# An expert for each tile of 128 slots in a mixture-of-experts feed-forward: 61 steps in place of 64

### What does this kernel compute?

```python
gate = jax.nn.softmax(flat_x @ w_gate.T, axis=-1)
topk_scores, topk_idx = jax.lax.top_k(gate, TOP_K)              # TOP_K = 2
cw = (jax.nn.one_hot(topk_idx, N_EXPERTS) * topk_scores[..., None]).sum(axis=1)
h = jax.nn.gelu(jnp.einsum('td,edh->teh', flat_x, W1) + b1, approximate=False)
y = jnp.einsum('teh,ehd->ted', h, W2) + b2                      # d = 256, h = 1024
out = jnp.einsum('ted,te->td', y, cw)                           # added to the input
```

### What was edited?

Each expert's share is now padded to a multiple of 128 slots, so that the two tiles of a step may belong to different experts, and 61 steps hold all slots. The first product, the activation and the bias of the second product go tile by tile, each with its own expert's number; the second product already went tile by tile, and now takes each tile's own number. NT is odd now, so the step that is left over stands behind the loop. Some small buffers are placed into others that are no longer used.

```diff
-NT = 2 * TILES // SUB + E - 1
+NT = -(-(2 * TILES + E - 1) // SUB)
...
-        t_exp = sb("t_exp", [P, NT])
-        t_expi = sb("t_expi", [P, NT], I32)
-        sid = sb("sid", [P, COLS], I32)
-        meta_cw = sb("meta_cw", [P, COLS])
+        t_exp = P12_sb[:, 0:COLS]
+        t_expi = P12_sb[:, P:P + COLS].bitcast(I32)
+        sid = sb("sid", [P, P], I32)
+        meta_cw = basis_sb[:, 0:COLS]
...
             def gelu(k, first):
-                e = act.value_load(t_expi[0:1, bass.ds(k, 1)], min_val=0, max_val=E - 1)
+                ex = [act.value_load(t_expi[0:1, bass.ds(k * SUB + u, 1)], min_val=0, max_val=E - 1) for u in range(SUB)]
...
                     for c in range(2):
-                        nc.scalar.activation(hg[q][:, 256 * c:256 * (c + 1)], bank(2 + q, 256, 256 * c), ACT.Gelu,
-                                             bias=b1_sb[:, bass.ds(e * FCH + (2 * q + c), 1)],
-                                             scale=1.0 / (WSCALE * XSCALE)).then_inc(S["gelu_done"], 1)
+                        for u in range(SUB):
+                            last = nc.scalar.activation(hg[q][:, 256 * c + P * u:256 * c + P * (u + 1)],
+                                                        bank(2 + q, P, 256 * c + P * u), ACT.Gelu,
+                                                        bias=b1_sb[:, bass.ds(ex[u] * FCH + (2 * q + c), 1)],
+                                                        scale=1.0 / (WSCALE * XSCALE))
+                        last.then_inc(S["gelu_done"], 1)
...
-            g(v.tensor_scalar(pdi, tot, float(SUB * P - 1), None, ALU.add))
-            g(v.tensor_scalar(pdj, pdi, 8, 8, ALU.arith_shift_right, ALU.logical_shift_left))
+            g(v.tensor_scalar(pdi, tot, float(P - 1), None, ALU.add))
+            g(v.tensor_scalar(pdj, pdi, 7, 7, ALU.arith_shift_right, ALU.logical_shift_left))
...
-                e = dve.value_load(t_expi[0:1, bass.ds(k, 1)], min_val=0, max_val=E - 1)
-                b2 = A[:, bass.ds(e * D + b2_at, D)]
-
-                v.scalar_tensor_tensor(out=ys[s].rearrange("p (u d) -> p u d", u=SUB),
-                                       in0=bank(6 + s).rearrange("p (u d) -> p u d", u=SUB), scalar=1.0 / WSCALE,
-                                       in1=b2.unsqueeze(1).broadcast_to((P, SUB, D)), op0=ALU.mult, op1=ALU.add)\
-                    .then_inc(S["y_biased"], 1)
+                for u in range(SUB):
+                    e = dve.value_load(t_expi[0:1, bass.ds(k * SUB + u, 1)], min_val=0, max_val=E - 1)
+                    last = v.scalar_tensor_tensor(out=ys[s][:, D * u:D * (u + 1)], in0=bank(6 + s, D, D * u),
+                                                  scalar=1.0 / WSCALE, in1=A[:, bass.ds(e * D + b2_at, D)],
+                                                  op0=ALU.mult, op1=ALU.add)
+                last.then_inc(S["y_biased"], 1)
...
             def w1_product(k, s, e, first):
...
-                        dst = bank(2 + q, 256, 256 * (f % 2))
-                        for c in range(2):
-                            hi = A16[:, bass.ds(e * 8192 + (c * HID + f * P), P)]
-                            lo = A16[:, bass.ds(e * 8192 + (2048 + c * HID + f * P), P)]
-                            t.matmul(dst, hi, xhi[s][:, 256 * c:256 * (c + 1)], start=c == 0, stop=False)
-                            t.matmul(dst, hi, xlo[s][:, 256 * c:256 * (c + 1)], start=False, stop=False)
-                            last = t.matmul(dst, lo, xhi[s][:, 256 * c:256 * (c + 1)], start=False, stop=c == 1)
+                        for u in range(SUB):
+                            dst = bank(2 + q, P, 256 * (f % 2) + P * u)
+                            for c in range(2):
+                                hi = A16[:, bass.ds(e[u] * 8192 + (c * HID + f * P), P)]
+                                lo = A16[:, bass.ds(e[u] * 8192 + (2048 + c * HID + f * P), P)]
+                                o = 256 * c + P * u
+                                t.matmul(dst, hi, xhi[s][:, o:o + P], start=c == 0, stop=False)
+                                t.matmul(dst, hi, xlo[s][:, o:o + P], start=False, stop=False)
+                                last = t.matmul(dst, lo, xhi[s][:, o:o + P], start=False, stop=c == 1)
...
             with pe.Fori(1, NT // 2 - 1) as i:
                 ex = experts_of(2 * i, 3)
-                step(2 * i, 0, i, ex[0], ex[1], False)
-                step(2 * i + 1, 1, i, ex[1], ex[2], False)
+                step(2 * i, 0, i, ex[0:2], ex[2:4], False)
+                step(2 * i + 1, 1, i, ex[2:4], ex[4:6], False)
```

More of the change, by code:

```diff
@@ L197, in build @@
         rowid1 = sb("rowid1", [P, TILES])
-        kcol_sb = sb("kcol_sb", [P, NT])
+        kcol_sb = sb("kcol_sb", [P, COLS])
         zero_row = sb("zero_row", [P, ROW // 2])
-        t_exp = sb("t_exp", [P, NT])
-        t_expi = sb("t_expi", [P, NT], I32)
-        sid = sb("sid", [P, COLS], I32)
-        meta_cw = sb("meta_cw", [P, COLS])
+        t_exp = P12_sb[:, 0:COLS]
+        t_expi = P12_sb[:, P:P + COLS].bitcast(I32)
+        sid = sb("sid", [P, P], I32)
+        meta_cw = basis_sb[:, 0:COLS]
         junk8 = [sb(f"junk8_{s}", [P, SUB * E]) for s in range(2)]
@@ L1076, in split_x @@
                     last = v.scalar_tensor_tensor(out=junk8[s][:, E * u:E * (u + 1)], in0=iota_sb[:, :],
-                                           scalar=t_exp[:, bass.ds(k, 1)], in1=cwg[s][u],
+                                           scalar=t_exp[:, bass.ds(k * SUB + u, 1)], in1=cwg[s][u],
                                            op0=ALU.is_equal, op1=ALU.mult,
@@ L1131, in _ @@
                 step(2 * i + 1, 1, False)
-            split_h(NT - 1, 1, NT - 2)
-            scale_y(NT - 2, 0, 16 * (NT - 3))
-            scale_y(NT - 1, 1, 16 * (NT - 2))
+            step(NT - 3, 0, False)
+            split_h(NT - 1, 0, NT - 2)
+            scale_y(NT - 2, 1, 16 * (NT - 3))
+            scale_y(NT - 1, 0, 16 * (NT - 2))
         @block.tensor
@@ L1293, in experts_of @@
             def experts_of(k, n):
-                return nc.values_load_multi_w_load_instructions(t_expi[0:1, bass.ds(k, n)], engines=[mybir.EngineType.PE],
+                return nc.values_load_multi_w_load_instructions(t_expi[0:1, bass.ds(k * SUB, n * SUB)], engines=[mybir.EngineType.PE],
                                                                 min_val=0, max_val=E - 1)[1]
@@ L1319, in w2_product @@
                     for f in range(FCH):
-                        hi = A16[:, bass.ds(e * 8192 + (4096 + f * D), D)]
-                        lo = A16[:, bass.ds(e * 8192 + (6144 + f * D), D)]
+                        hi = A16[:, bass.ds(e[u] * 8192 + (4096 + f * D), D)]
+                        lo = A16[:, bass.ds(e[u] * 8192 + (6144 + f * D), D)]
                         o = 256 * f + P * u
@@ L1333, in _ @@
             turn_x(1, 1, 16, None)
-            w1_product(0, 0, experts_of(0, 1)[0], True)
+            w1_product(0, 0, experts_of(0, 1), True)
             def step(k, s, half, e0, e1, first):
@@ L1342, in _ @@
             ex = experts_of(0, 3)
-            step(0, 0, 0, ex[0], ex[1], True)
-            step(1, 1, 0, ex[1], ex[2], True)
+            step(0, 0, 0, ex[0:2], ex[2:4], True)
+            step(1, 1, 0, ex[2:4], ex[4:6], True)
             with pe.Fori(1, NT // 2 - 1) as i:
                 ex = experts_of(2 * i, 3)
-                step(2 * i, 0, i, ex[0], ex[1], False)
-                step(2 * i + 1, 1, i, ex[1], ex[2], False)
[L1349 to L1352, removed]
+                step(2 * i, 0, i, ex[0:2], ex[2:4], False)
+                step(2 * i + 1, 1, i, ex[2:4], ex[4:6], False)
+            ex = experts_of(NT - 3, 3)
+            step(NT - 3, 0, NT // 2 - 1, ex[0:2], ex[2:4], False)
+            w1_product(NT - 1, 0, ex[4:6], False)
+            w2_product(NT - 2, 1, ex[2:4], NT - 3)
+            w2_product(NT - 1, 0, ex[4:6], NT - 2)
 def kernel(**inputs):
@@ L1412 @@
     arr["pad_row_d"] = TOKENS + 1 + np.arange(P, dtype=f)[:, None] + P * np.arange(SUB, dtype=f)[None]
-    arr["kcol"] = np.tile((SUB * P * np.arange(NT, dtype=f))[None], (P, 1))
+    arr["kcol"] = np.tile((P * np.arange(COLS, dtype=f))[None], (P, 1))
     nc = bacc.Bacc("TRN2", target_bir_lowering=False, num_devices=1)
```

### What did one profiled run look like?

How to read it: one execution, slowest core, us unless ns; L and a number is a source line. 1 busy time by engine, 2 the same in 40 slices (tenths; PEclk the granted TensorE clock), 3 DMA queues, 4 the chain that set the end, 5 groups by cost and what they waited for, 6 DMA issues and landing times.

```text
span 1158.5 us, 28818 instructions
## 1 busy us (share of the span) xinstructions
PE 957.0 (83%) x8983; PEld 828.3 (71%) x8984; DVE 767.1 (66%) x1818; ACT 394.1 (34%) x740; POOL 547.6 (47%) x431
## 2 busy tenths in 40 slices
PE   6897849616413649999999999999999999999995
PEld 4664539615303638888888888888888888888884
DVE  8917978998697965656656565565656556565562
ACT  1013417436645633232232323323232232323321
POOL 5683436326553543454544545444453544445443
PEclk9998979755556879999999999999999999999998
DMA  6750074263472021332323223232332323233232
GB/s 182 188 123 1 1 162 149 93 277 124 147 179 109 0 93 25 52 46 46 54 39 54 43 50 50 42 55 41 51 46 46 52 41 55 41 51 49 43 46 28
DMA packets 51850, 86.04 MB, mean 74 GB/s; under 512 B 14587, under 2 KB 39426, under 8 KB 51298
## 3 DMA queue, kind: packets, MB, share of 16 engines
q0 software_dynamic: 26448, 39.21, 20.5%
q1 hardware_dynamic: 8828, 30.70, 8.7%
q10 hardware_dynamic: 16536, 15.65, 4.1%
HBM read 48.86 MB, written 32.49 MB: 70 GB/s over the span
## 4 chain that ended last, share of the span: by engine, by line
PE 64%; DVE 17%; DMA 7%; issue 5%; POOL 4%; ACT 2%; DVEq 1%; SPq 1%; POOLq 0%; ACTq 0%
PE PS L1308 10%; PE PS L1309 10%; PE PS L1310 10%; PE PS L1323 10%; PE PS L1325 10%; PE PS L1324 9%; DMA arena<-in_table,idx 4%; DVE arena L888 4%; PE PS L1289 2%; DMA ring_arena<-in_wts 2%; DVE arena L929 2%; PE PS L1267 2%; DVE arena L1026 1%; POOL arena L366 1%; DVE stats_all L895 1%
## 5 line engine op out<-in xcount | busy, mean ns | idle before, releaser
L664 ACT ACTIVATE arena<-PS,b_sb 128x256 f32<-128x256 f32 x512 | 214.9, 471 | 488.8 <-PE PS L1310 488.2
L483 POOL DMA_INDIRECT out_rows<-arena,sid x128 | 204.5, 1598 | 351.5 <-DVE arena L1113 311.1
L1308 PE MATMUL PS<-arena 128*128 128x256 f16 x1024 | 280.1, 273 | 12.5 <-issue 12.0
L1309 PE MATMUL PS<-arena 128*128 128x256 f16 x1024 | 279.8, 273 | 0.0
L1310 PE MATMUL PS<-arena 128*128 128x256 f16 x1024 | 279.8, 273 | 0.0
L1324 PE MATMUL PS<-arena 128*128 x1024 | 279.1, 273 | 0.0
L1323 PE MATMUL PS<-arena 128*128 x1024 | 279.1, 273 | 0.0
L1325 PE MATMUL PS<-arena 128*128 x1024 | 279.1, 273 | 0.0
L1092 DVE TENSOR_TENSOR arena<-arena 128x512 f16<-128x512 f32 x256 | 180.4, 705 | 8.7
L1076 DVE SCALAR_TENSOR_TENSOR junk<-iota_sb,t_exp,arena 128x8 f32<-128x8 f32 x128 | 24.9, 226 | 220.9 <-PE PS L1289 220.9
L469 POOL DMA_INDIRECT arena<-rows,sid x128 | 138.3, 1080 | 51.2 <-issue 38.1
(11 more groups left out here) (213 smaller groups left out, 1272.2 us busy)
## 6 DMA issues: line engine op xcount, KB each, us to landing
ring_arena<-in_wts SPq DMA_DIRECT2D x32, 512.0 KB, 4.4
out_rows<-arena ACTq DMA_DIRECT2D x1, 7296.0 KB, 20.2
ring_arena<-in_xP SPq DMA_DIRECT2D x18, 384.0 KB, 4.0
arena<-arena SPq DMA_DIRECT2D x4, 1024.0 KB, 13.5
rows<-arena ACTq DMA_DIRECT2D x1, 3840.0 KB, 15.5
rows<-arena ACTq DMA_DIRECT2D x1, 2304.0 KB, 10.1
arena<-rows,sid POOLq DMA_INDIRECT x128, 2.9
out_rows<-arena,sid POOLq DMA_INDIRECT x128, 3.8
```

The source lines that it names most:

```text
L483: pool.indirect_dma_start(out, bass.IndirectOffsetOnAxis(ap=sid[:, c:c + 1], axis=0), ys[k % 2][:, D * u:D * (u + 1)], None, compute_op=AL ...
L664: nc.scalar.activation(hg[q][:, 256 * c:256 * (c + 1)], bank(2 + q, 256, 256 * c), ACT.Gelu, bias=b1_sb[:, bass.ds(e * FCH + (2 * q + c), 1)],
L1308: t.matmul(dst, hi, xhi[s][:, 256 * c:256 * (c + 1)], start=c == 0, stop=False)
L1309: t.matmul(dst, hi, xlo[s][:, 256 * c:256 * (c + 1)], start=False, stop=False)
```

### How long did it take before?

| | before |
|---|---|
| median time | 1166.29 us (1164.06 to 1166.94) |
| time of the profiled execution | 1160.27 us |
| its span | 1158.5 us |
| TensorE matmul busy | 957.0 us (83%) |
| VectorE busy | 767.1 us (66%) |
| ScalarE busy | 394.1 us (34%) |
| GpSimd busy | 547.6 us (47%) |
| L1308, L1309, L1310 (first product), each | 1024 matmuls of 256 columns |
| L1323, L1324, L1325 (second product), each | 1024 matmuls of 256 columns |
| L664 (activation), 128x256 | 512 times, mean 471 ns |
| L1105 (bias of the second product), 128x512 | 64 times, mean 692 ns |
| first matmul of the first product | at 427.67 us |

### What happened to the run time?

The edit cost 14.6% of the run time.

The changed kernel takes 1336.18 us (1333.27 to 1336.74, 4 runs) beside 1165.45 us of the kernel before: 170.7 us more, a ratio of 1.146 (95% interval 1.1436 to 1.1483).

The account below looks back on a forecast made before the run. TensorE was taken to bound the kernel: -34 us for three fewer steps, +24 for short matmuls, addresses and expert numbers, +2 for the rest, 8 us less, taken as 12: 1154 us, range 1138 to 1195.

Parts of the forecast that it names:

- the surcharge on short matmuls whose addresses hang on a register: First product: register addresses coming twice as often were estimated to add another 0.1 us a step.
- the short matmuls themselves: First product: 96 matmuls of 128 columns take 5.4 us against 5.25, 0.15 us more a step.
- the strongest way to the slow side: TensorE's sequencer, preparing two addresses per three short matmuls, makes pitch 70 ns: 1.3 us a step, 80 us; slower overall 0.33.
- The two guessed terms: Register addresses in the first product, 0.1 us a step, and six expert numbers between pairs, 0.3 us a pair.
- a further 4 us: Whole kernel: the sum gave 8 us less, but 12 us less was taken, calling two guesses careful.
- Six expert numbers in place of three: Gap between pairs of steps: loading six numbers lengthens it by 0.3 us a pair, less than in proportion.
- Three steps fewer: Whole loop: three steps of 11.2 us each saved give back 34 us.
- The smaller activations and biases: ScalarE has the same elements in smaller pieces and waits for TensorE; VectorE's second number load and smaller bias cost 1 us.

### Why was the prediction wrong?

The prediction was 1154 us, faster; the kernel takes 1336 us.

**The main cause.** In the changed kernel TensorE's sequencer is the bound of the first product. It computes two weight addresses for every three matmuls of 128 columns, 0.12 us from one to the next, and a group of three takes 0.25 us, where the array needs 0.17. With nothing changed but these addresses made fixed (which takes the wrong experts' weights, but as many matmuls and loads of them), the product went from 7.9 us (the mean of 8.45 and 7.30) to 5.36 us and the kernel from 1336.18 to 1163.83 us. Before, the same two computations stood beside three matmuls of 256 columns, 0.33 us of array time, and were hidden. The array's own speed did not matter: with the clock at its lower level for 3.3 us of a product in the changed kernel, that product took as long as one at the full clock (8.43 us busy in both).

**Where the prediction failed.** The step that failed is the surcharge on short matmuls whose addresses hang on a register: 0.1 us a step was added as an estimate, over the 0.15 us of the short matmuls themselves. The first product grew by 2.64 us a step on average (7.88 against 5.24), 161 us over 61 steps; 0.12 us of it are the short matmuls, so 2.5 us stand where 0.1 was put. The mechanism had been named as the strongest way to the slow side, but at a pitch (distance from one matmul's start to the next) of 63 to 70 ns; the mean pitch is 82 ns (7.88 us over 96). The range was cut short besides: a pitch of 70 ns makes some 1230 us by the prediction's own terms, and the range ended at 1195, where half of that effect leads. The two guessed terms were also called careful, and a further 4 us were taken off for it; both were far too small. The estimate rested on no row. The trace of the kernel before had one: it lists the sequencer's address computations, one for each matmul of the line (starts between 520 and 1100 us, duration ns min/median/max):

```profile
L1308 PEldq FUSED_REGOPS  x832: 46/46/51, 523.7 to 1098.8; - x167
...
L1308 PE MATMUL PS<-arena x829: 272/273/281, 523.8 to 1099.7; 128*128 128x256 f16 x166
```

Even at the recorded 46 ns, two of them use more than half of the 168 ns of three short matmuls. And behind a gap, where the sequencer is not ahead, the old kernel's loads of weights show what one costs:

```profile
703.37 0.10 PEld L1308 LDWEIGHTS PS<-arena 128*128 x1 [0.70 <-issue]
703.38 0.10 PEld L1309 LDWEIGHTS PS<-arena 128*128 x1
703.49 0.10 PEld L1310 LDWEIGHTS PS<-arena 128*128 x1
703.62 0.10 PEld L1308 LDWEIGHTS PS<-arena 128*128 x1
```

The group took 0.25 us there already, 703.37 to 703.62. Taken as the bound of three short matmuls, that row alone gives 32 groups of 0.25 us, 8 us a product, and 2.76 us more a step: 168 us over 61 steps.

**A second term, mis-sized too.** Six expert numbers in place of three were put at 0.3 us a pair of steps, less than in proportion. In the changed kernel the gap between two pairs, from the last start to the next, grew from 0.69 to 2.06 us, 1.37 us a pair, 42 us in all. In the trace each number has register operations of its own, 0.3 us apart; 0.9 us of the 1.37 are these. The rest goes away when the sequencer is ahead: with the first product at 256 columns in the changed kernel the gap is 1.60 us, with fixed addresses 1.49. The kernel before, with three more numbers loaded and nothing else, had gaps of 1.59 and 2.24 us in turn and took 1210.94 us, 45 us more. Its gaps of 1.59 us confirm the 0.9; the longer ones come from loads of 1.47 us, which the changed kernel does not have, and some 7 us from stretches at the lower clock, so the 45 us are not a measure of this term.

**What held.** Three steps fewer are worth 34 us: with the first product back at 256 columns, the changed kernel took 1159.44 us, 6.2 us less than before, which is 34 us less 28 us for the gaps. Short matmuls run at 0.056 us when nothing else binds: with only the first product going by tiles, both tiles sharing their addresses, the kernel before took 1179.77 us, 14 us more. The smaller activations and biases cost nothing that shows, as ScalarE and VectorE waited for TensorE throughout.

### What carries over to other kernels?

Halving the columns of a matmul halves the time in which its control work must hide. Where weights are picked by a register, count the addresses that are newly computed for each matmul, and set their cost beside the array's time for the same matmuls. Read that cost behind a gap, where the sequencer has no lead and its pace can be seen; in the steady state it hides behind the array, and the busy share of TensorE stays above 80% on either side of the change. If tiles must have experts of their own, let one computed address serve as many matmuls as it can (no run here tried this with an expert for each tile), and count each value brought into a register as work of the sequencer's.

### What was not expected of the hardware?

- A register operation between matmuls is recorded at 46 ns, but holds back the load of weights behind it by about 0.11 us, and the next one follows 0.12 us after it.
- With the sequencer as the bound, a fall of the array's clock cost nothing: two products of the changed kernel, at a granted clock of 0.80 and of 1.00, were both busy for 8.43 us. In the kernel before with three more numbers loaded, where the array is the bound, such a fall took a product from 5.24 to 6.9 us.
- In the changed kernel six numbers read in one load cost hardly more than three (0.82 against 0.77 us); it is the register operations behind the load, 0.3 us for each number, that widen the gap. But in the kernel before with three more numbers, every second load of six took 1.47 us, and no trace here shows why.
- The lead of the sequencer moves costs between stages: with the first product at 256 columns or at fixed addresses, the gap of the six numbers is 0.46 or 0.57 us shorter than in the changed kernel, although the same numbers are loaded.
